# Reordered end of the second layer's cross-attention: a projection ahead of an item's heads, the experts' first attention an item earlier

**Profiler page.** One profiled execution on the slowest core, in us unless ns is written; L12 is line 12 of the kernel. 1 busy time (PEld: TensorE's weight loads), 2 busy tenths in 40 slices (PEclk: granted clock), 3 DMA queues, 4 the chain that ended last, 5 costly groups with the idle time before them and its releaser, 6 DMA issues.

```text
span 203.4 us, 3871 instructions; the slowest of 8 cores (201.7 to 203.4 us)
## 1 busy us (share of the span) xinstructions
PE 191.6 (94%) x1376; PEld 157.3 (77%) x1376; DVE 155.2 (76%) x329; ACT 130.3 (64%) x252; POOL 72.8 (36%) x93
## 2 busy tenths in 40 slices
PE   7788989999999998999998999999999999999994
PEld 2477867789989895666875889888998979887773
DVE  0277978787784899886789786774587888999984
ACT  2266947565570679683667886566399789866630
POOL 0012545255240103643406968585200006432220
PEclk9999999999999999999999999999999999999999
DMA  5999741000033000000042203303403008100001
GB/s 85 244 255 210 187 141 49 2 0 5 0 103 106 0 3 0 0 0 2 16 92 83 91 24 94 101 7 103 106 0 104 5 4 231 79 0 2 0 0 52
DMA packets 16565, 13.15 MB, mean 65 GB/s; under 512 B 3625, under 2 KB 14451, under 8 KB 16419
## 3 DMA queue, kind: packets, MB, share of 16 engines
q1 hardware_dynamic: 16547, 12.91, 24.4%
HBM read 12.63 MB, written 0.28 MB: 63 GB/s over the span
## 4 chain that ended last, share of the span: by engine, by line
PE 68%; DVE 15%; ACT 7%; DMA 3%; issue 3%; POOL 2%; SPq 1%; DVEq 0%
PE banks L80 13%; PE banks L81 11%; PE banks L82 11%; PE banks L590 7%; PE banks L560 7%; PE banks L540 6%; DMA ctx_raw<-in_ctx 3%; DVE kp_l L1536 2%; PE banks L484 2%; DVE x_prob L1483 2%; PE banks L651 1%; DVE x_mx L1476 1%; ACT x_pT L1131 1%; DVE f_w_l L1702 1%; PE banks L471 1%
## 5 line engine op out<-in xcount | busy, mean ns | idle before, releaser
L1921 POOL TENSOR_TENSOR x_prob<-x_prob,x_ri 128x308 f32<-128x308 f32 x32 | 21.7, 699 | 26.4 <-DVE x_ri L1491 26.3
L1342 ACT ACTIVATE f_h<-banks,f_cols 128x256 f32<-128x256 f32 (+1 forms) x48 | 24.5, 547 | 6.7 <-PE banks L82 5.9
L1781 DVE TENSOR_TENSOR f_hl<-f_h,f_hh 128x512 fp32r<-128x512 f32 x32 | 22.8, 722 | 3.1 <-ACT f_hh L1349 1.7
L2003 POOL TENSOR_TENSOR f_acc<-f_acc,f_part 128x256 f32<-128x256 f32 (+1 forms) x10 | 11.4, 1141 | 35.2 <-ACT f_acc L1395 19.4
L1131 ACT COPY x_pT<-banks 77x512 f32<-77x512 f32 x32 | 17.1, 582 | 8.0 <-PE banks L540 7.8
L80 PE MATMUL banks<-f_hh,f_w_h 128*128 128x256 f32 (+1 forms) x58 | 20.7, 356 | 1.1 <-POOL f_hl L1952 0.5
L80 PE MATMUL banks<-xh,f_w_h 128*128 128x256 f32 (+1 forms) x58 | 20.4, 352 | 0.6 <-ACT f_h L1208 0.4
L81 PE MATMUL banks<-xl,f_w_h 128*128 128x256 f32 (+1 forms) x58 | 19.3, 334 | 0.0
L81 PE MATMUL banks<-f_hl,f_w_h 128*128 128x256 f32 (+1 forms) x58 | 19.3, 332 | 0.0
L82 PE MATMUL banks<-f_hh,f_w_l 128*128 128x256 f32 (+1 forms) x58 | 19.2, 331 | 0.0
L82 PE MATMUL banks<-xh,f_w_l 128*128 128x256 f32 (+1 forms) x58 | 19.2, 331 | 0.0
(11 more groups left out here) (234 smaller groups left out, 491.7 us busy)
## 6 DMA issues: line engine op xcount, KB each, us to landing
raw<-in_L_ffn_W SPq DMA_DIRECT2D x8, 512.0 KB, 4.4
wo<-in_L_xattn_Wo SPq DMA_DIRECT2D x2, 512.0 KB, 7.8
f_gb<-gates_by_expert SPq DMA_DIRECT2D x2, 512.0 KB, 5.6
f_gb<-gates_by_expert SPq DMA_DIRECT2D x1, 1024.0 KB, 8.7
raw<-in_L_xattn_Wv SPq DMA_DIRECT2D x2, 384.0 KB, 6.4
raw<-in_L_xattn_Wq SPq DMA_DIRECT2D x2, 256.0 KB, 5.9
f_h<-in_L_ffn_up_w SPq DMA_DIRECT2D x1, 512.0 KB, 8.5
f_h<-in_L_ffn_down_w SPq DMA_DIRECT2D x1, 512.0 KB, 5.8
```

Of the source, the lines that this page charges most:

```text
L1342: last = S_.activation(h1[:, s % RING1, hs], bank(s % 2, P, hs.stop - hs.start, hs.start), ACT.Relu, bias=cols[:, c:c + 1])
L1781: V.tensor_tensor(hl1[:, b], h1[:, b], hh1[:, b].bitcast(F32), ALU.subtract).then_inc(M["h_lo"], 1)
L1921: G.tensor_tensor(prob[:, j % 3, hs], prob[:, j % 3, hs], ri[:, j % 2, hs].unsqueeze(2).broadcast_to([P, HALF, NK]), ALU.mult).then_inc(X[ ...
```

**Timings so far.**

| what | before |
|---|---|
| time, median of 3 runs (lowest to highest) | 205.44 us (205.32 to 205.64) |
| the profiled execution: its own time | 205.14 us |
| the profiled execution: span of the slowest core (all cores) | 203.4 us (201.7 to 203.4) |
| PE busy in the span | 191.6 us, 94% |
| VectorE busy | 155.2 us, 76% |
| ScalarE busy | 130.3 us, 64% |
| GpSimd busy | 72.8 us, 36% |
| share of the chain that ended last: PE, VectorE, ScalarE | 68%, 15%, 7% |
| granted TensorE clock, 40 slices | full in all of them |
| PE busy, 125 to 130, 130 to 135, 135 to 140, 140 to 145 us | 5.00, 4.86, 4.73, 4.92 us |
| mean of one ScalarE copy of transposed probabilities (L1131), two for an item | 582 ns |

**Reference program.**

```python
x = x + xattn(layernorm(x), ctx, L0)     # 16 heads of 64, 77 keys of width 96
x = x + ffn0(layernorm(x))               # 16 routed experts of 64, 2 shared chunks
x = x + xattn(layernorm(x), ctx, L1)
x = x + ffn1(layernorm(x))
...
def ffn1(x):                             # B, S, H, D, E = 4, 128, 128, 512, 8
    q, k, v = x @ Wq + bq, x @ Wk + bk, x @ Wv + bv
    attn = softmax(q @ k.T / sqrt(H))
    x = x + (attn @ v @ Wo + bo)
    gates = softmax(x @ Wg + bg)
    hmid = relu(einsum('bsh,ehd->bsed', x, W1) + b1)
    eout = einsum('bsed,edh->bseh', hmid, W2) + b2
    return x + einsum('bse,bseh->bsh', gates, eout)
```

**Modification.** The projection of batch 1 moves from behind to ahead of `attended` of item 4 (the fifth item) in slot 6, and ScalarE takes the exponentials of item 6 ahead of the copy of item 4. The projection of batch 3 goes to bank 4 in place of bank 6. VectorE normalises the first pair's tokens in slot 7 ahead of the maxima of item 7; their transposes move from slot 8 to the end of slot 7, queries and keys from behind `attended` of item 6 to ahead of it with the scores behind them, and maxima, subtraction and exponentials from `f1_start` into slot 8. The values move into `f1_start`. ScalarE rounds weight piece 7 in `f1_start`, and there copies the transposed attention weights ahead of rounding piece 8; it also takes all copies of attended items. The second half of batch 3's projection moves behind the hidden state's transposes, the filler matmuls there go from six to one, and VectorE subtracts the low part of the hidden state ahead of the update of batch 3. In `f1` the second pair's transposes, queries and keys move back by an up or a down product. No arithmetic is added or left out, apart from the five fillers.

```diff
@@ -95,7 +95,7 @@
-    return L == 1 and j != ITEMS - 2
+    return L == 1
@@ -335,6 +335,10 @@
         WO_SLOTS = {5: (0,), 6: (1,), 9: (2, 3)}
+
+        def wo_ps(L, b):
+
+            return bank(4, P, P) if (L, b) == (1, 3) else bank(WO_BANK[b], P, P)
@@ -572,7 +576,7 @@
-                pe.wait_ge(S["oT_sb"], second_half(b) + 1 if 1 in halves or WO_BANK[b] == 6 else second_half(b) - 1)
+                pe.wait_ge(S["oT_sb"], second_half(b) + 1 if 1 in halves or (L, WO_BANK[b]) == (0, 6) else second_half(b) - 1)
@@ -586,9 +590,12 @@
             def projected_half(L, b, half):
-                for c in range(HALF * half, HALF * (half + 1)):
-                    last = T.matmul(bank(WO_BANK[b], P, P), oT[:, c, b % PAIR], wo[L][:, c * P:(c + 1) * P], start=c == 0, stop=c == NCH - 1)
-                if half == 1:
+                projected_part(L, b, HALF * half, HALF * (half + 1))
+
+            def projected_part(L, b, c0, c1):
+                for c in range(c0, c1):
+                    last = T.matmul(wo_ps(L, b), oT[:, c, b % PAIR], wo[L][:, c * P:(c + 1) * P], start=c == 0, stop=c == NCH - 1)
+                if c1 == NCH:
                     last.then_inc(X[L]["wo_psum"], 1)
@@ -602,10 +609,13 @@
                     projected(L, 2, (0,))
+                if (L, k) == (1, 6):
+                    projected(1, 1)
                 if 2 <= k < ITEMS + 2:
...
                 for b in WO_SLOTS.get(k, ()):
-                    projected(L, b, (1,) if b == 2 else (0, 1))
+                    if (L, k) != (1, 6):
+                        projected(L, b, (1,) if b == 2 else (0, 1))
                 fill(k, False)
@@ -839,8 +849,9 @@
                     if k == 8:
-                        f1_tokens_T(0)
+                        f1_qk(0)
                         projected(1, 2, (0,))
+                        f1_scores(0)
                     return
@@ -853,9 +864,8 @@
                     T.transpose(bank(7, P, P, 2 * P), bv1[:], ident[:]).then_inc(M["t_psum"], 1)
-                if k == 8:
-                    f1_qk(0)
-                    f1_v(0)
+                if k == 7:
+                    f1_tokens_T(0)
@@ -877,13 +887,14 @@
                     pe.wait_ge(M["by_pool"], 1)
-
-                    pe.wait_ge(X[1]["sub"], ITEMS)
+                    pe.wait_ge(X[1]["sub"], ITEMS - 1)
                 else:
...
                 split3(T, bank(BANK1["q"][pr], P, PW), qk_h[:, 0:P], qk_l[:, 0:P], xh[:, ts], xl[:, ts])
+                if pr == 0:
+                    pe.wait_ge(X[1]["sub"], ITEMS)
                 split3(T, bank(BANK1["k"][pr], P, PW, PW), qk_h[:, P:], qk_l[:, P:], xh[:, ts], xl[:, ts]).then_inc(M["qk_psum"], 1)
@@ -991,15 +1002,15 @@
                 weights_T(1, ITEMS - 1)
-                f1_scores(0)
-                attended(1, ITEMS - 1)
+                f1_v(0)
                 projected(1, 2, (1,))
                 f1_weights_T(0)
+                attended(1, ITEMS - 1)
+                f1_attended(0)
                 projected(1, 3, (0,))
-                f1_attended(0)
+                f1_hidden_T(0)
                 projected(1, 3, (1,))
-                f1_hidden_T(0)
-                keep_f1_clock(6)
+                keep_f1_clock(1)
@@ -1010,10 +1021,10 @@
                 f1_up(1)
+                f1_up(2)
                 f1_tokens_T(1)
-                f1_up(2)
+                f1_down(0)
                 f1_qk(1)
-                f1_down(0)
                 f1_v(1)
@@ -1141,9 +1152,11 @@
                     weights_T(1, 0)
+                if (L, k) == (1, 6):
+                    exps(L, k)
                 if 2 <= k < ITEMS + 2 and attended_on_act(L, k - 2):
                     attended(L, k - 2)
-                if k < ITEMS:
+                if k < ITEMS and (L, k) != (1, 6):
                     exps(L, k)
@@ -1275,17 +1288,18 @@
                     w_hi(k)
+                if k == 7:
+                    f1_tokens(0)
+                if k == 8:
+                    f1_tokens_sb(0)
+                    f1_queries(0)
+                    f1_exps(0)
...
                     values(1, 7, values_bank(1, 7))
-                if k == 8:
-                    f1_tokens(0)
-                    w_hi(7)
-                    f1_tokens_sb(0)
-                    f1_queries(0)
@@ -1349,23 +1363,23 @@
             def f1_start():
+                w_hi(7)
                 weights_T(1, ITEMS - 1)
+                f1_weights_T(0)
                 w_hi(8)
-                f1_exps(0)
                 attended(1, ITEMS - 1)
                 w_hi(9)
-                f1_weights_T(0)
                 f1_hidden(0)
...
                 f1_relu(0)
-                f1_tokens(1)
                 f1_hi(0)
                 f1_relu(1)
-                f1_tokens_sb(1)
                 f1_gate_exps(0)
                 f1_relu(2)
+                f1_tokens(1)
+                f1_tokens_sb(1)
                 f1_queries(1)
@@ -1498,7 +1512,7 @@
                 dve.wait_ge(X[L]["bo_added"], b // PAIR + 1)
-                V.tensor_tensor(xb(b), xb(b), bank(WO_BANK[b], P, P), ALU.add).then_inc(X[L]["x_upd"], 1)
+                V.tensor_tensor(xb(b), xb(b), wo_ps(L, b), ALU.add).then_inc(X[L]["x_upd"], 1)
@@ -1511,6 +1525,8 @@
                     keys_lo(1, 7, KEYS1_BANK[7])
+                if (L, k) == (1, 7):
+                    normalise(3, 0)
                 if k < ITEMS and (L, k) != (0, 1):
@@ -1785,9 +1801,10 @@
                     if k == 7:
-                        normalise(3, 0)
+                        f1_tokens_lo(0)
                     if k == 8:
-                        f1_tokens_lo(0)
+                        f1_keys()
+                        f1_maxima(0)
                     return
@@ -1795,24 +1812,21 @@
                     moments(3, 0, (X[1]["x_upd"], PAIR))
-                if k == 8:
-                    f1_keys()
-                    f1_values(0)
             def f1_start():
-                f1_maxima(0)
                 f1_softmax(0)
+                f1_values(0)
                 updated(1, 2)
                 f1_hidden(0)
+                f1_hidden_lo(0)
                 updated(1, 3)
...
             def f1():
-                f1_hidden_lo(0)
+                f1_gate_maxima(0)
                 normalise(3, 1)
-                f1_gate_maxima(0)
+                f1_lo(0)
                 f1_tokens_lo(1)
-                f1_lo(0)
                 f1_lo(1)
```

**Predicted.** The prediction took PE as the limit around the change. Gains of 1.8 us less 0.9 and 0.4 us left 0.5 us, with perhaps 0.2 us more: 204.8 us, 203.9 to 205.8 us likely, with a 0.57 chance of faster by over 0.2%.

**Outcome.** The kernel now needs 0.62% less time.

The kernel after takes 204.93 us, median of 20 runs, and the kernel before 205.92 us in 20 runs taken alongside. The ratio is 0.9938 with a 95% interval of 0.9914 to 0.9962: faster by 0.4% to 0.9%, 0.8 to 1.8 us. The medians hold all runs and the ratio leaves out those in which some cores had a lower granted clock (three of the kernel after, at 222.6 to 223.4 us), so it is not quite their quotient.

What follows compares the result with a forecast made beforehand.

Steps and rivals of the forecast that it cites:

- The step on the early projection: Item 6's transposes: batch 1's projection ends about 1.0 us earlier, removing a stall of 0.45 us and some 0.2 us ahead.
- The step on the fillers: At the hidden state's rounding: five fillers fewer free 1.18 us of PE; half a projection, 0.9 us, covers the rounding.
- the earlier low part: Hidden state ahead of the experts: its low part, subtracted sooner, perhaps gains 0.2 us more.
- The step on ScalarE: Slots 7 and 8: ScalarE's queue leaves PE 0.9 us idle before the attention scores; item 7's copies cost 0.4 us.
- The step on the tail: Rest of the expert block: PE-bound, so it should keep the gain.

**Why the prediction was right on the whole and wrong in its terms.**

The prediction was 204.8 us, 0.3% faster, with a range of 203.9 to 205.8 us; measured were 204.93 us against 205.92 us, 0.6% faster by the ratio (0.4% to 0.9%). The direction is right and the time within the range, but the forecast gain of 0.5 to 0.7 us was 1.04 us by the stages of the traces, and several terms were mis-sized, some of them in opposite directions.

**What made the kernel faster.** TensorE's matmul stream (PE) waits less for the other engines. The traces are cut here at PE instructions, as medians of eight cores: the stage runs from the start of batch 0's projection to the first product of the experts, the tail from there to the end. The stage fell by 1.52 us, from 22.67 to 21.15 us, through three reorderings whose worth depends on each other. Batch 1's projection ahead of item 4's products alone shortened this stage by 0.19 us; with half of batch 3's projection put behind the hidden state's transposes as well it was 0.70 us shorter; with the experts' attention moved an item forward in addition, 1.52 us. Taken away one at a time from the finished kernel, the early projection costs 1.23 us, the half behind the transposes 0.90 us and the attention's move 0.82 us; the last figure holds some smaller changes beside it, and the move was not run alone. The tail became 0.48 us longer (58.63 to 59.11 us), which leaves 1.04 us.

**The step on the early projection: right mechanism, wrong account.** The prediction said that the projection's move brings the sums and the division of item 6 up to 0.9 us forward and removes a stall of 0.65 us. Of this, 0.45 us compares two rows of the chain, the second of which (0.87 us) starts only where the instruction before it ends; from start to start the transposes of items 6 and 7 take 1.21 and 0.87 us, so with 0.21 us ahead of them the stall was 0.55 us. The sums did come forward, by 1.23 us against the start of the stage. But with this part alone the stage fell by only 0.19 us. Two chains had ended together: the division of item 6, and item 7's maxima and subtraction on VectorE with what waits behind them, which is the normalisation of the first pair's tokens and, over item 7's exponentials, ScalarE's copies for item 6. With the first chain shortened PE waited 0.41 us for the normalised tokens instead. The row of the stalled transposes showed the first chain only. And in the full change the part was worth 1.23 us, far more than its stall, because the first pair's tokens are now normalised ahead of item 7's maxima on VectorE. With the projection late, the maxima start 10.29 us into the stage and not 9.07 us, although their scores on PE ended 1.8 us before them. The Trainium skill states the rule ("Perfetto Trace Analysis", section "Tensor Engine Instruction (MATMUL, LD_WEIGHTS)"): VectorE, ScalarE and GpSimd are strict queues. This trace agrees: the ready maxima (132.79 us in that run) stood behind the normalisation of 131.50 us, which waited for a root from GpSimd.

**The step on the fillers: wrong cause, size met by luck.** The prediction put down 1.18 us of PE time for five fillers, with half a projection to cover the rounding, and perhaps 0.2 us for the earlier low part. With one filler and nothing else the stage stayed at 22.67 us: the fillers lay in the wait for the rounding of the hidden state, whose low part was ready only 0.1 us before the first product. What gave time there was useful work in the wait: with half a projection back ahead of the transposes the stage was 0.90 us longer. The earlier low part gave about 0.35 us: from the hidden state's transposes to the experts' first product it took 1.70 us with one filler in the kernel before and 1.35 us in the finished kernel, with the half in that stretch or ahead of it; no run moved the low part alone. The two make 1.25 us, near the 1.18 us that were put down to the fillers.

**The step on ScalarE: right path and nearly the right wait, too late in time.** The prediction had item 7's exponentials 11.2 us into the stage, the scores of the experts' attention 13.9 us, an idle time of 0.9 us ahead of them and 0.4 us more ahead of item 7's products. Measured: exponentials at 10.72 us, scores at 13.09 us, and 0.1 us ahead of item 7's products (0.31 us from start to start for 0.22 us of work). The chain that ended last runs through ScalarE there, from the copy of item 5 at 132.96 us to the scores at 135.78 us, as forecast. PE's idle time ahead of the scores is 0.83 us in two places: 0.54 us ahead of the queries and keys, for the rounded tokens (1.42 us from start to start for 0.88 us of work), and 0.29 us ahead of the scores, for the queries (1.18 us for 0.89 us). The forecast had the size, but not the wait for the tokens, whose low part VectorE subtracts behind item 7's subtraction. All of it came 0.5 to 0.8 us earlier than forecast: steps overlap at their ends (exponentials from 133.41 us for 0.72 us, copies from 134.04 us), and the early projection, counted with 0.65 us, holds off 1.23 us in this order.

**What the forecast did not have: what the forward move covers.** The prediction gave it only costs. Without it, and with the other two reorderings in place, PE waited 0.43 us for the copies of item 7 (0.88 us from the start of the scores to the products, for 0.45 us of work), 0.35 us for the softmax (1.24 us for 0.89 us), 0.67 us for the addition to the hidden state (1.12 us for 0.45 us) and 0.42 us for the first pair's normalised tokens (1.29 us for 0.87 us). With it, the softmax has run under items 6 and 7, item 7's products cover the copy of the transposed weights, and a half projection covers the addition; PE's starts show 0.1 us or less at each of the first three places, and no wait for the normalised tokens. The old waits add up to 1.87 us, the new ones to 1.03 us: the 0.54 and 0.29 us above, and 0.2 us behind the scores. PE's work in the stage is the same in both kernels, and the difference of 0.84 us is the 0.82 us between them. That the transposed attention weights are copied ahead of the rounding of a weight piece has no part in it: with the rounding first the stage was 21.16 us against 21.15 us.

**The step on the tail: wrong.** The prediction had the expert block keep the gain. It gave 0.48 us back. Half of batch 3's projection now stands behind the transposes and batch 3's update behind the low part, and this delays the moments and the normalisation of the second pair: the update starts 0.04 us ahead of the experts' first product and not 1.49 us. The low part's place alone is enough for that: with the half put back ahead of the transposes the update started 0.18 us ahead and the tail stayed at 59.10 us. In the kernel before with the early projection, the half behind and the old order within the experts, the transposes of the second pair waited 0.7 us for their tokens and the tail was 0.95 us longer than with the early projection alone. In the finished kernel the old order within the experts still shows that wait, with a tail of 59.22 us; the new order brings 0.11 us of it back. So a delay of 0.8 to 0.9 us early in the tail is traced to the late tokens (the product of the second pair's attention starts 11.50 us into the tail and not 10.66 us); no run put the update back to its old place. That some 0.35 us of it are made up 16 to 19 us into the tail is only seen: the idle time of VectorE ahead of one subtraction there is 0.43 us in the finished kernel and 0.78 us in the kernel before. Why is open, and no run was made for it.

So the gain was underrated by 0.8 to 1.0 us in the stage, and a loss of 0.48 us in the tail was missing. That the time itself came out within 0.13 us is also owed to the kernel before, which took 205.92 us in the runs beside this one and 205.44 us in those that the prediction started from.

**What to carry to other kernels.**

When an engine waits on a chain, ask which other chain would end next: a removed wait is worth only the distance to it (here 0.19 of 0.55 us), while the same move can be worth far more once something else depends on it (1.23 us). Padding inside a wait cost nothing here and its removal gave nothing; the gain came from the work put in its place, and then the next question is what that work used to release early, here the second pair's tokens. Cut two traces at the same instructions and compare stretches on all cores: 0.1 us stood out that way where the run times resolved no better than 0.25%.

**What was not expected of the hardware.**

With one filler in place of six, PE was busy 4.40 us of the 5 us between 140 and 145 us and 4.17 us of the next five, and the granted clock stayed full, so the fillers gave no clock back here (the windows view of that kernel: stretch, length, busy us of PE, PE's weight loads, VectorE, ScalarE and GpSimd, granted clock, DMA share, GB/s):

```profile
140.00:145.00 5.00, 4.40 (x37) 3.78 (x33) 2.58 (x9) 2.04 (x5) 2.20 (x2) 1.00 0.36 104
145.00:150.00 5.00, 4.17 (x33) 4.03 (x34) 3.09 (x11) 3.26 (x10) 1.64 (x3) 1.00 0.19 55
```

The Trainium skill says of the clock ("TensorE: Matmul & The Clock Gate", section "What's actually happening"): "the default state is throttled, and activity releases the throttle". The rows fit that, as PE was at work for most of both stretches; no run here was made to test it.

The two instructions that normalise the first pair's tokens took 0.59 to 0.60 us on every core in the four kernels that have them behind item 7's subtraction, and 1.37 us on every core in the five that have them ahead of its maxima. There GpSimd's division of item 6 runs at the same time, as in the kernel after:

```profile
130.40 1.36 POOL L1935 TENSOR_TENSOR x_prob<-x_prob,x_ri 128x308 f32<-128x308 f32 x2
130.47 1.37 DVE L1470 TENSOR_SCALAR xn<-x,mv,rstd 128x128 f32<-128x128 f32 x2 [0.18 <-POOL rstd L1914]
```

In the kernel before the same division ends about as they start (130.96 us and 1.36 us). An earlier normalisation there is a case between: a subtraction on GpSimd ends in the midst of it, and it takes 0.90 us.

```profile
107.90 1.28 POOL L1914 TENSOR_TENSOR f_w_l<-raw,f_w_h 128x512 fp32r<-128x512 f32 x1
...
108.62 0.90 DVE L1456 TENSOR_SCALAR xn<-x,mv,rstd 128x128 f32<-128x128 f32 x2
...
132.27 0.59 DVE L1456 TENSOR_SCALAR xn<-x,mv,rstd 128x128 f32<-128x128 f32 x2
```

That GpSimd's work is what slows them is read from these overlaps; no run moved it away. So the forward move has a cost of 0.77 us on VectorE that the forecast did not have. In the finished kernel it hardly shows, as item 7's subtraction and the copy that stands ahead of its exponentials on ScalarE both end at about 133.4 us; with the projection late it lies on the chain.
